# Looped groups in the MoE tail, rows kept in one SBUF buffer, and gathers six groups ahead

### What is the reference?

```python
def _moe(x, wg, w1, b1, w2, b2):
    cap = int(CAP_FACTOR * S) // E
    gates = softmax(xf @ wg)
    idx = argmax(gates)
    loc = sum((cumsum(one_hot(idx), 0) - 1.0) * one_hot(idx), -1)
    keep = loc < cap
    slot = where(keep, idx * cap + loc, E * cap)
    disp = zeros((E * cap, D)).at[slot].set(xf, mode='drop').reshape(E, cap, D)
    h = einsum('ecd,edf->ecf', disp, w1) + b1
    y = einsum('ecf,efd->ecd', h, w2) + b2
    return where(keep, gate_val * y[slot], 0.0)
y1 = _ln(x + _mha(x, ...), ln1_g, ln1_b)
y2 = _ln(y1 + _moe(y1, wg, w1, b1, w2, b2), ln2_g, ln2_b)
x = x + 0.5 * y2
```

### What was edited?

The rows of all 16 groups have a place of their own in `xs`, and the results overwrite the first half of each gathered row there; the ring `res` is gone. Some tiles of the first part share the space of the last four groups. TensorE, ScalarE and VectorE go through the groups in a loop of two groups for each turn, with the first two and the last two outside it. ScalarE copies each gathered group to a small tile `y1` for the transposes, and VectorE copies the group's gate values to `gnow`. GpSimd stays unrolled, gathers six groups ahead, and waits for the gather of two groups before. Two of the eight one-hot steps multiply by the gate on VectorE.

```diff
-    RING = 8
+    AHEAD = 6
+    MINE = (2, 5)
+        xs = ph.sb("xs", [P, NG, GT, 2 * C])
+        late = xs[:, NG - 4:NG, :, :].rearrange("p g t c -> p (g t c)")
-        xs = ph.sb("xs", [P, RING, GT, 2 * C])
-        res = ph.sb("res", [P, RING, GT, C])
+        y1 = ph.sb("y1", [P, 2, GT, C])
+        s_got, s_sent = core.indirect[0:2], core.indirect[2]
...
+        def got(eng, n, u):
+            eng.wait_ge(s_got[u], (n - u) * (8 * GT) + got0 + 16 * GT)
+        def row(n, t, lo, hi):
+            return xs[:, bass.ds(n, 1), t, lo:hi].rearrange("p o c -> p (o c)")
...
             def gather(n):
+                if n >= 2:
+                    got(pool, n - 2, n % 2)
...
-            for n in range(RING):
+            for n in range(AHEAD):
                 gather(n)
             for n in range(NG):
                 pool.wait_ge(s_fin, n + 1)
                 for t in range(GT):
                     i = n * GT + t
                     pool.indirect_dma_start(out, bass.IndirectOffsetOnAxis(ap=inv[:, i:i + 1], axis=0),
-                                            res[:, n % RING, t, :], None).then_inc(s_sent[n % RING], 16)
-                if n + RING < NG:
-                    gather(n + RING)
+                                            xs[:, n, t, 0:C], None).then_inc(s_sent, 16)
+                if n + AHEAD < NG:
+                    gather(n + AHEAD)
...
             for q in range(TILES // CT):
+                if q in MINE:
+                    continue
                 act.wait_ge(s_onm, q + 1)
...
+            def place(n, u):
+                got(act, n, u)
+                if not under(n, 2):
+                    act.wait_ge(s_tps, 2 * n - 2)
+                act.nop(nofuse=True)
+                nc.scalar.copy(y1[:, u, :, :], all_rows(n, 0, C)).then_inc(s_y1, 1)
...
+            place(0, 0)
+            place(1, 1)
+            xT_out(0, 0)
+            def body(n, u):
+                if not ends(n, 2):
+                    place(n + 2, u)
+                if not ends(n, 1):
+                    xT_out(n + 1, 1 - u)
+                if not ends(n, 1) and not under(n, 1):
+                    seeds(n + 1, 1 - u)
+                root(n, u)
+                if not under(n, 1):
+                    normalise(n - 1, 1 - u)
+            groups(act, NG, 2, 2, body)
...
+                if q in MINE:
+                    dve.wait_ge(s_onm, q + 1)
+                    V.tensor_tensor(ona[:, u, :, TILES:2 * TILES], ona[:, u, :, TILES:2 * TILES], over(gate[:, at], TILES, 2),
+                                    ALU.mult).then_inc(s_mine, 1)
...
+            def body(n, u):
+                sums(n, u)
+                if not under(n, 1):
+                    factors(n - 1, 1 - u)
+                if not under(n, 2):
+                    scale(n - 2)
+            groups(dve, NG, 2, 2, body)
```

More of the change, by code:

```diff
@@ L1040, in _, with tail @@
             y_shift(NG - 1, (NG - 1) % 2)
-def tail(core, name, logits, rows, w12d, b12d, out, base0):
+def tail(core, name, logits, rows, w12d, b12d, out, turn):
     nc = core.nc
-    RING = 8
+    AHEAD = 6
     CT = TILES // NG * 2
+    MINE = (2, 5)
     with Phase(core, name) as ph:
@@ L1056, in tail, with shared @@
             "mx", "se", "first", "keep", "loc", "rank", "drop", "dscan", "t2", "t3"))
-        dif, ex, cand = (tile(n, TILES, NE) for n in ("dif", "ex", "cand"))
-        hot, scan, a3, b3 = (tile(n, NE, TILES) for n in ("hot", "scan", "a3", "b3"))
+        xs = ph.sb("xs", [P, NG, GT, 2 * C])
+        late = xs[:, NG - 4:NG, :, :].rearrange("p g t c -> p (g t c)")
+        def shared(k, n, count, *shape):
+            names = " ".join("abcd"[:len(shape)])
+            return [late[:, k + i * n:k + (i + 1) * n].rearrange(f"p ({names}) -> p {names}", **dict(zip(names.split(), shape)))
+                    for i in range(count)]
+        dif, ex, cand = shared(0, TILES * NE, 3, TILES, NE)
+        hot, scan, a3, b3 = shared(3 * TILES * NE, TILES * NE, 4, NE, TILES)
         onest = tile("onest", TILES)
@@ L1071, in tail @@
         ib, ib_f = tile("ib", P, dt=I32), tile("ibf", P)
-        onb = tile("onb", 2, CT, P)
-        ona = tile("ona", 2, CT, 2 * TILES)
+        onb, ona = shared(7 * TILES * NE, 2 * CT * P, 2, 2, CT, P)
         ni = tile("ni", TILES, dt=I32)
@@ L1087, in tail @@
                                                    ("rs", [P, 2, GT]), ("nb", [P, 2, GT])))
-        s_got, s_sent = core.indirect[0:RING], core.indirect[8:8 + RING]
+        s_got, s_sent = core.indirect[0:2], core.indirect[2]
+        got0, sent0 = turn * 16 * TILES // 2, turn * 16 * TILES
         s_tps, s_tsb, s_zps, s_sum, s_st, s_mv, s_ve, s_sd, s_inv2, s_rs, s_norm, s_scaled, s_fin, s_marked, s_seed = (
@@ L1091, in tail, with ends, all_rows, expert @@
                                 "marked", "seed"))
+        gnow = ph.sb("gnow", [P, 2, GT])
+        s_gnow, s_mine, s_y1 = ph.sem("gnow"), ph.sem("mine"), ph.sem("y1")
         bank = [core.ps[:, i, :] for i in range(8)]
-        def got(eng, n):
-            eng.wait_ge(s_got[n % RING], base0 + 16 * GT * (n // RING + 1))
+        def ends(n, k):
+            return isinstance(n, int) and n >= NG - k
+        def got(eng, n, u):
+            eng.wait_ge(s_got[u], (n - u) * (8 * GT) + got0 + 16 * GT)
+        def row(n, t, lo, hi):
+            return xs[:, bass.ds(n, 1), t, lo:hi].rearrange("p o c -> p (o c)")
+        def all_rows(n, lo, hi):
+            return xs[:, bass.ds(n, 1), :, lo:hi].rearrange("p o t c -> p (o t) c")
+        def expert(n, u):
+            return bass.ds((n - u) * (C // 2), C)
         block = ph.block()
@@ L1112, in gather @@
             def gather(n):
+                if n >= 2:
+                    got(pool, n - 2, n % 2)
                 for t in range(GT):
                     i = n * GT + t
-                    pool.indirect_dma_start(xs[:, n % RING, t, :], None, rows,
+                    pool.indirect_dma_start(xs[:, n, t, :], None, rows,
                                             bass.IndirectOffsetOnAxis(ap=inv[:, i:i + 1], axis=0)
-                                            ).then_inc(s_got[n % RING], 16)
+                                            ).then_inc(s_got[n % 2], 16)
             pool.wait_ge(s_inv, 1)
-            for n in range(RING):
+            for n in range(AHEAD):
                 gather(n)
@@ L1126, in _ @@
                     pool.indirect_dma_start(out, bass.IndirectOffsetOnAxis(ap=inv[:, i:i + 1], axis=0),
-                                            res[:, n % RING, t, :], None).then_inc(s_sent[n % RING], 16)
-                if n + RING < NG:
-                    gather(n + RING)
-            for q in range(RING):
-                pool.wait_ge(s_sent[q], base0 + 16 * TILES // RING)
+                                            xs[:, n, t, 0:C], None).then_inc(s_sent, 16)
+                if n + AHEAD < NG:
+                    gather(n + AHEAD)
+            pool.wait_ge(s_sent, sent0 + 16 * TILES)
         @block.scalar
@@ L1144, in _, with xT_out @@
                 ins.then_inc(s_ong, 1)
-            def xT_out(n):
+            def place(n, u):
[4 more added lines that the diff above has]
+                nc.scalar.copy(y1[:, u, :, :], all_rows(n, 0, C)).then_inc(s_y1, 1)
+            def xT_out(n, u):
                 for k in range(KB):
                     act.wait_ge(s_tps, 2 * n + k + 1)
-                    if n >= 2:
-                        act.wait_ge(s_zps, 2 * (n - 1))
-                    nc.scalar.copy(xT[:, n % 2, k, :], bank[2 * (n % 2) + k]).then_inc(s_tsb, 1)
@@ L1153, in seeds @@
-            def seeds(n):
-                at = n * NE // NG * C
-                for h in range(2):
[L1156 to L1161, removed]
+                    if not under(n, 2):
+                        act.wait_ge(s_zps, 2 * n - 2)
@@ L1162, in root, with seeds @@
+                    nc.scalar.copy(xT[:, u, k, :], bank[2 * u + k]).then_inc(s_tsb, 1)
+            def seeds(n, u):
+                for h in range(2):
+                    if not under(n, 2):
+                        wait_apart(act, s_sum, 2 * n - 3 + h)
+                    nc.scalar.copy(bank[4 + 2 * u + h].rearrange("p (t c) -> p t c", t=2),
+                                   over(b12[:, expert(n, u)], 2, 1)).then_inc(s_seed, 1)
+            def root(n, u):
                 act.wait_ge(s_ve, n + 1)
-                nc.scalar.activation(ve[:, n % 2, :], ve[:, n % 2, :], ACT.Sqrt).then_inc(s_sd, 1)
@@ L1165, in normalise @@
-            def normalise(n):
-                r = n % RING
-                act.wait_ge(s_rs, n + 1)
+                nc.scalar.activation(ve[:, u, :], ve[:, u, :], ACT.Sqrt).then_inc(s_sd, 1)
+            def normalise(n, u):
+                wait_apart(act, s_rs, n + 1)
                 for t in range(GT):
-                    ins = nc.scalar.activation(res[:, r, t, :], res[:, r, t, :], ACT.Identity,
```

(85 more changed lines are left out.)

### Where does the old version spend its time?

The page is one execution under the profiler, slowest core; times in us unless marked ns, Lnnn a source line. Parts: engine busy times, 40 slices in busy tenths (PEclk is TensorE's granted clock), DMA queues, the critical chain, the costliest instruction groups (busy, mean ns, idle before and its releaser), DMA issues. The chain is left out here.

```text
span 3059.7 us, 56011 instructions
## 1 busy us (share of the span) xinstructions
PE 2415.0 (79%) x15896; PEld 1461.5 (48%) x15896; DVE 2162.7 (71%) x5633; ACT 1665.3 (54%) x3995; POOL 819.3 (27%) x855
## 2 busy tenths in 40 slices
PE   6789999836469868888888888888876999996562
PEld 5556666525335523333333333333355666664452
DVE  3468888757569867777777777777735788886474
ACT  2145544435324438877877887787840544453352
POOL 0024433317734420000000000000011333442276
PEclk8889999968779969999999999999998999998796
DMA  9411111115435463434333344443225111111253
GB/s 300 159 46 63 61 43 62 35 63 175 132 117 169 162 112 81 92 82 94 81 80 81 81 81 83 92 90 79 48 83 172 46 46 62 62 55 50 80 163 107
DMA packets 233240, 288.08 MB, mean 94 GB/s; under 512 B 40320, under 2 KB 201152, under 8 KB 232080
## 3 DMA queue, kind: packets, MB, share of 16 engines
q1 hardware_dynamic: 208144, 226.15, 28.5%
q0 software_dynamic: 16384, 50.35, 5.3%
q10 hardware_dynamic: 8448, 8.39, 0.8%
HBM read 191.67 MB, written 93.11 MB: 93 GB/s over the span
## 5 line engine op out<-in xcount | busy, mean ns | idle before, releaser
L1944 DVE CUSTOM_DVE_ANT_0 banks<-banks,attn_bias 128x128 f32<-128x128 f32 (+7 forms) x1024 | 764.7, 773 | 235.5 <-PE banks L1801 202.4
L1904 ACT ACTIVATE attn_probT<-banks 128x512 f32<-128x512 f32 x1152 | 661.7, 602 | 240.3 <-PE banks L1818 230.1
L1801 PE MATMUL banks<-attn_kst,attn_qst 96*128 96x512 bf16 (+3 forms) x1536 | 428.0, 342 | 93.7 <-DVE attn_low L1944 53.4
L1818 PE MATMUL banks<-attn_qst,attn_kst 99*128 99x256 bf16 (+3 forms) x2176 | 427.4, 288 | 85.5 <-ACT banks L1892 58.4
L1818 PEld LDWEIGHTS banks<-attn_qst,attn_kst 99*128 99x128 bf16 x2176 | 179.5, 99 | 333.0 <-ACT banks L1892 158.6
L1840 PE MATMUL banks<-attn_probT,attn_vb 128*32 128x256 f32 (+3 forms) x4352 | 325.8, 410 | 5.5 <-ACT attn_oT L1916 0.9
L2002 POOL CAST attn_lowp<-attn_lowT 128x32 bf16<-128x32 f32 x64 | 13.5, 211 | 1031.6 <-DVE attn_lowT L1952 1031.6
L544 PE MATMUL banks<-ffn_a_xT,winT 128*128 128x512 f32 x512 | 250.9, 613 | 6.7 <-ACT ffn_a_kT L745 2.9
L1892 ACT COPY banks<-attn_biasT 128x512 f32<-128x512 f32 x384 | 234.4, 610 | 23.6 <-DMA attn_biasT<-neardT 23.6
L1801 PEld LDWEIGHTS banks<-attn_kst,attn_qst 96*128 96x128 bf16 x1536 | 132.2, 99 | 238.5 <-DVE attn_low L1944 154.0
L715 ACT ACTIVATE ffn_a_prob<-banks,ffn_a_negm 128x128 f32<-128x128 f32 x512 | 182.9, 380 | 13.1 <-DVE ffn_a_negm L853 11.5
(11 more groups left out here) (253 smaller groups left out, 4493.2 us busy)
## 6 DMA issues: line engine op xcount, KB each, us to landing
attn_qst<-qparts SPq DMA_DIRECT2D x384, 64.0 KB, 2.8
attn_kst<-kparts SPq DMA_DIRECT2D x192, 128.0 KB, 5.0
attn_biasT<-neardT SPq DMA_DIRECT2D x128, 192.0 KB, 5.9
const_w<-in_L_ffn_w_dram SPq DMA_DIRECT2D x16, 1024.0 KB, 12.3
rows<-ffn_a_xb SPq DMA_DIRECT2D x32, 512.0 KB, 2.9
rows<-ffn_a_y SPq DMA_DIRECT2D x32, 512.0 KB, 3.2
attn_bias<-neard SPq DMA_DIRECT2D x128, 128.0 KB, 2.1
qparts<-qkv_part SPq DMA_DIRECT2D x32, 384.0 KB, 2.8
```

What stands on the lines that cost most here:

```text
L1801: mm = nc.tensor.matmul(score[k % 2][:, a:e], qst[0:K6, u, half, hh, ii * P:(ii + 1) * P], kst[0:K6, u, hh, a:e], start=True, stop=True)
L1818: mm = nc.tensor.matmul(tbank[t % 3][:, at:at + nb * P], kst[:, u, hh, j * P:(j + 1) * P], qst[:, u, half, hh, x:x + nb * P], start=(k == ...
L1904: nc.scalar.activation(probT[:, g % 2, i, 0:w], tbank[t % 3][:, 0:w], ACT.Exp, scale=-1.0).then_inc(s_exp, 1)
L1944: nc.vector.tensor_tensor_reduce(out=part, in0=part, in1=bias[:, hh, T - w:T], scale=1.0, scalar=BIG, op0=ALU.add, op1=ALU.min, accum_out= ...
```

### How long did it take before?

| what | value |
|---|---|
| time, median of 3 | 3061.45 us (3059.99 to 3064.51) |
| profiled execution | 3061.46 us, span 3059.7 us |
| busy in the span | PE 79%, DVE 71%, ACT 54%, POOL 27% |
| instructions | PE 15896, DVE 5633, ACT 3995, POOL 855 |
| first gather of the two tails | 681.0 us and 2882.58 us |

### What was expected?

The prediction took GpSimd's gathers and scatters to bound the two tails. New idle time of 6 to 9 us less about 2 us gave plus 4 to 7 us per tail, about plus 10 us in all: 3071 us, range 3061 to 3087.

### What happened to the run time?

Run time went up by 0.8%.

The changed kernel takes 3084.68 us (median of 8, 3079.05 to 3092.17) against 3060.81 us for the kernel before on the same chip. The ratio is 1.008 with a 95% interval of 1.0068 to 1.0093, so it is slower by about 24 us. The profiled execution took 3083.92 us, with a span of 3082.1 us against 3059.7 us.

What follows compares the result with a forecast made beforehand.

Steps and rivals of the forecast that it cites:

- GpSimd sets the length of the tails: Both tails: from first gather to last scatter GpSimd hardly ever waits and sets the end; the other engines run ahead.
- The new wait for the first finished group: Each tail, after the gathers ahead end at 2912.5 us: first finish at 2919 to 2921, so 6 to 9 us idle.
- the copy of each gathered group: ScalarE, each tail: about 1.05 us per group, ahead of the transposes' copy-out, so the first finished group comes later.
- four blocks of four issues: Behind the first scatter: about 20 us for the other engines' chain of about 13 us, so GpSimd should not wait again.
- Two one-hot steps moved from ScalarE to VectorE: One-hot stage: two of eight steps go from ScalarE to one VectorE multiply, giving back about 2 us for each tail.
- The 128 issues: GpSimd, each tail: 64 gathers and 64 scatters, about 0.96 to 1.02 us each; count and alternation stay, so the chain's length stays.
- The loops lie off GpSimd's chain: Both tails: loops on TensorE, ScalarE and VectorE lie off the chain of GpSimd issues that sets the end.
- The two terms of the forecast's sum: Each tail: 6 to 9 us new idle time, less about 2 us from one-hot steps; plus 4 to 7 us.

### Why was the prediction right, and where it missed?

The main cause of the loss is the depth of the gathers: six groups ahead instead of eight, so that GpSimd waits for finished groups in each tail, once at the start and once behind the last gather. With that one number set back to eight, and all else of the change kept, the kernel took 3063.39 us against 3062.55 us before (ratio 1.0003, 0.9992 to 1.0014), and the waits were gone. With the kernel before cut to six ahead, and nothing else changed, it took 3085.5 us (ratio 1.0079, 1.006 to 1.0098), as slow as the whole change at 3084.68 us (1.008).

- **GpSimd sets the length of the tails: right.** From the first gather to the start of the last scatter it takes 164 us in each tail before the change, without a wait. After it, it takes 182.7 and 180.5 us, and 14.1 and 11.9 us of that are waits for finished groups.
- **The new wait for the first finished group, put at 6 to 9 us for each tail: right.** It is 7.4 us in the first tail and 5.9 us, just under the forecast, in the second. The depth alone makes 4.0 us of it, as the kernel before with six ahead shows. The forecast laid the rest on the copy of each gathered group, which ScalarE does ahead of the copy-out of the transposes. With that copy and the loops as straight code the wait is 6.0 and 5.8 us, and the first transposes begin 1.4 us later than in the kernel before with six ahead. No run took the copy away alone, so its share is a reading.
- **The step that failed: four blocks of four issues, about 20 us, cover the other engines' chain, so GpSimd should not wait again.** That holds only while a gather stands between two scatters. Behind the last gather there is none. With the 16 groups counted from 0, the finish of group 12 needs the gathers of group 15, because TensorE transposes group 15 before it multiplies group 14 and VectorE takes up group 14 before it finishes group 12. Only the scatters of groups 10 and 11 lie between, two blocks or about 10 us. From the issue of the last gather to that finish it takes 16.9 us (3034.96 to 3051.8 us in the second tail), so GpSimd waits again: 6.7 us in the first tail and 6.0 us in the second, 12.7 us that the sum lacked. In the kernel before with six ahead this wait is 4.7 and 4.6 us, so the depth alone makes most of it. The length of the chain was not the error. It was put at about 13 us, without saying from where; from the landing of the last gather, 3.7 us after its issue, it takes 13.2 us.
- **Two one-hot steps moved from ScalarE to VectorE, put at 2 us for each tail: right.** The part up to the first gather fell from 58.0 to 55.4 us, 2.6 us for each tail. In the other three kernels with the moved steps it is 55.4 to 56.8 us, so the gain is 1.2 to 2.6 us.
- **The 128 issues, and so GpSimd's chain, keep their length: wrong by 8.7 us in all.** An issue that starts while VectorE scales or adds up a finished group, in one operation of 1.22 us, ends only some 0.85 us after that operation. The two tails have 41 such issues of more than 1.05 us, against 11 before. It is not peculiar to the whole change: the kernel before with six ahead has issues 5.7 us longer in sum, and the straight code 4.4 us.
- **Not foreseen at all: a shorter end.** From the last scatter to the end of the tail it takes 4.1 and 4.6 us less than before. With the scatters counted on eight semaphores again, as before the change, 2.0 and 2.4 us of that were gone. By chance this shorter end is as large as the longer issues, 8.7 us, and hides them in the sum.
- **The loops lie off GpSimd's chain: right for the waits.** With straight code in their place the kernel took 3082.2 us (ratio 1.0055, 1.0036 to 1.0074), and GpSimd waited 12.1 and 11.9 us in the two tails, against 14.1 and 11.9 us with the loops.

So the time came out at 3084.68 us, 14 us above the predicted 3071 us and inside its range of 3061 to 3087 us. The two terms of the forecast's sum came to 13.3 - 5.3 = 8.0 us, close to the 10 us forecast; the wait behind the last gather, 12.7 us, is the term left out. No term of the forecast reached the upper end of its range, so that the range held the result is partly luck.

### What carries over to other kernels?

Check the depth of a prefetch in three places: the fill, the steady state and the drain, where nothing is left to fetch. In the drain the issuing engine has fewer instructions to hide the last chain behind. The depth is enough where the instructions that the issuer still has between a fetch and the work that depends on it last at least as long as that chain. Here the chain took 16.9 us from the issue of a gather; four blocks of issues (about 20 us) covered it in the steady state, and two blocks (about 10 us) did not in the drain. A buffer that holds every group, as here, leaves room for more depth, so a smaller depth is worth a check by itself.

### What did the runs show of the hardware?

In these traces the issue of a GpSimd indirect DMA that starts inside a VectorE operation on 128x1024 f32 with both inputs in SBUF is held until that operation is over. The timeline of the changed kernel shows it (L1153 is a scatter; L1412 and L1415 are the scaling and the last addition of a group):

```profile
2939.66 1.00 POOL L1153 DMA_INDIRECT out_dram<-ffn_t_xs,ffn_t_inv  x1 [0.30 <-issue]
2940.55 1.22 DVE L1412 TENSOR_TENSOR ffn_t_xs<-ffn_t_xs,row_ln_g 128x1024 f32 x1
2940.96 1.67 POOL L1153 DMA_INDIRECT out_dram<-ffn_t_xs,ffn_t_inv  x1 [0.30 <-issue]
2941.97 1.22 DVE L1415 TENSOR_TENSOR ffn_t_xs<-ffn_t_xs  x1 [0.20 <-DVE ffn_t_xs L1412]
2942.94 1.10 POOL L1153 DMA_INDIRECT out_dram<-ffn_t_xs,ffn_t_inv  x1 [0.30 <-issue]
2944.34 0.97 POOL L1153 DMA_INDIRECT out_dram<-ffn_t_xs,ffn_t_inv  x1 [0.30 <-issue]
```

The issue of 1.67 us ends at 2942.63 us, 0.86 us after the scaling ends at 2941.77 us; the one of 1.10 us ends at 2944.04 us, 0.85 us after the addition ends at 2943.19 us. The kernel before shows the same in its timeline (L1366 is the scaling there, L1369 the addition):

```profile
2963.66 1.22 DVE L1366 TENSOR_TENSOR ffn_t_res<-ffn_t_res,row_ln_g 128x1024 f32<-128x1024 f32 x1
2963.84 1.92 POOL L1126 DMA_INDIRECT out_dram<-ffn_t_res,ffn_t_inv  x1 [0.30 <-issue]
2964.91 1.22 DVE L1369 TENSOR_TENSOR ffn_t_res<-ffn_t_res,ffn_t_xs 128x1024 f32<-128x1024 f32 x1
2966.06 0.99 POOL L1126 DMA_INDIRECT out_dram<-ffn_t_res,ffn_t_inv  x1 [0.30 <-issue]
```

The long issue ends at 2965.76 us, 0.88 us after the scaling ends at 2964.88 us. It is not held for the addition, which starts only 0.03 us behind. The six traces of this case have 177 issues of more than 1.05 us, the first gather of each tail aside. Every one of them started inside one of these two operations and ended 0.81 to 0.88 us after it; an issue that was already running when such an operation started was never lengthened beyond 1.05 us. How often that happens depends on how the two engines fall in step: 41 times in the changed kernel and 20 times with its loops written as straight code. No run took the overlap away alone, so its price stays a reading of the traces. The Trainium skill, in "SBUF — State Buffer", section "Who interferes with whom", states that a VectorE instruction with two SBUF inputs contends with a GpSimd instruction that reads SBUF. By that rule, an indirect DMA that reads its row numbers from SBUF would be held as it is here, and the traces agree, with up to 1.1 us for one issue (2.02 against 0.95 us).

The other surprise is the end of a tail. With the scatters counted on eight semaphores and eight waits, in place of one, it took 16.4 and 10.8 us against 14.5 and 8.5 us, 2.0 and 2.4 us more, in one trace each; why is not shown.
